# Transposing the first chunk gather by gather, with identity products ahead on TensorE

**Profile.** The page is one execution under the profiler, slowest core; times in us unless marked ns, Lnnn a source line. Parts: engine busy times, 40 slices in busy tenths (PEclk is TensorE's granted clock), DMA queues, the critical chain, the costliest instruction groups (busy, mean ns, idle before and its releaser), DMA issues.

```text
span 384.8 us, 4989 instructions
## 1 busy us (share of the span) xinstructions
PE 366.3 (95%) x1744; PEld 277.9 (72%) x1744; DVE 317.7 (83%) x588; ACT 225.2 (59%) x372; POOL 36.3 (9%) x35
## 2 busy tenths in 40 slices
PE   0989999999999999999999999999999999999995
PEld 0555454556687978657887988875688988888884
DVE  0179999989998999996868899987766567899895
ACT  3215864445436399766543389985326148799990
POOL 5210500000105300001002010010001010010000
PEclk9999999999999999999999999999999999999999
DMA  4590200030000100000010000000010000000002
GB/s 123 188 423 20 56 0 0 3 109 1 2 0 14 43 0 1 2 1 2 0 56 1 2 0 0 0 3 1 0 56 0 2 0 2 0 3 0 0 29 82
DMA packets 4392, 11.76 MB, mean 31 GB/s; under 512 B 1040, under 2 KB 1424, under 8 KB 3984
## 3 DMA queue, kind: packets, MB, share of 16 engines
q1 hardware_dynamic: 3600, 9.34, 6.4%
q0 software_dynamic: 768, 2.11, 2.0%
HBM read 9.35 MB, written 2.10 MB: 30 GB/s over the span
## 4 chain that ended last, share of the span: by engine, by line
PE 81%; issue 8%; DVE 5%; POOL 2%; ACT 1%; DMA 1%; POOLq 0%; DVEq 0%; ACTq 0%
PE pf L1876 16%; PE pa L1876 12%; PE pa L1869 10%; PE pf L2073 10%; PE pf L2053 6%; PE pf L1869 5%; PE pa L1988 5%; PE pa L2073 3%; PE pa L1882 2%; PE pa L1919 2%; PE pf L1988 2%; PE pa L1961 1%; PE pf L2002 1%; PE pf L1882 1%; POOL rs L410 1%
## 5 line engine op out<-in xcount | busy, mean ns | idle before, releaser
L2073 PE MATMUL pf<-wf,ring 128*128 128x256 f32 x192 | 44.0, 380 | 0.0
L2073 PEld LDWEIGHTS pf<-wf,ring 128*128 128x128 f32 x192 | 36.0, 190 | 5.4 <-issue 0.5
L2053 PE MATMUL pf<-w_hi,ring_r 128*128 128x256 f32 x132 | 24.5, 282 | 0.0
L559 ACT ACTIVATE sact<-pf 128x512 f32<-128x512 f32 (+1 forms) x18 | 10.8, 598 | 23.1 <-PE pf L1876 22.9
L1876 PE MATMUL pf<-fx_hi,wup_lo 128*128 128x512 f32 x66 | 21.3, 403 | 0.0
L2053 PE MATMUL pf<-w_lo,ring_r 128*128 128x256 f32 x72 | 20.5, 290 | 0.7 <-DVE ring_r L1235 0.7
L603 ACT ACTIVATE ring<-ring_i 128x512 f32<-128x512 int32 x24 | 14.9, 627 | 10.0 <-DVE ring_i L1292 9.9
L2053 PEld LDWEIGHTS pf<-w_hi,ring_r 128*128 128x128 f32 x132 | 20.7, 188 | 0.0
L1876 PE MATMUL pf<-fx_lo,wup_hi 128*128 128x512 f32 x66 | 20.7, 394 | 0.0
L1876 PE MATMUL pf<-fx_hi,wup_hi 128*128 128x512 f32 x66 | 20.7, 395 | 0.0
L416 POOL TENSOR_TENSOR msz<-msz,vecs 128x4 f32<-128x4 f32 x4 | 4.8, 1200 | 163.5 <-ACT msz L542 163.5
(11 more groups left out here) (297 smaller groups left out, 977.7 us busy)
## 6 DMA issues: line engine op xcount, KB each, us to landing
out<-resid SPq DMA_DIRECT2D x8, 256.0 KB, 2.0
wup_lo_raw<-w_up SPq DMA_DIRECT2D x1, 1408.0 KB, 7.9
wf_lo_raw<-w_f SPq DMA_DIRECT2D x1, 1024.0 KB, 11.3
wf<-w_f SPq DMA_DIRECT2D x1, 1024.0 KB, 4.8
wqkv_lo_raw<-w_qkv SPq DMA_DIRECT2D x1, 768.0 KB, 4.0
w_lo_raw<-w SPq DMA_DIRECT2D x1, 768.0 KB, 9.3
wmix<-w_mix SPq DMA_DIRECT2D x1, 512.0 KB, 5.0
wexp_lo_raw<-w_exp SPq DMA_DIRECT2D x1, 256.0 KB, 2.8
```

Source lines behind the costliest of these rows:

```text
L2053: mm = nc.tensor.matmul(ps[:, c0:c0 + D], x[:, j, cols], w[:, j, :], start=False, stop=(j == UP - 1 and p == 1), skip_group_check=True)
L2073: mm = nc.tensor.matmul(FPS[c][t // 2][:, (t % 2) * D:(t % 2 + 1) * D], F[c].hq[:, g % 4, t * P:(t + 1) * P], wf2[:, g, :], start=(g == 0 ...
```

**Starting point.**

| | before |
|---|---|
| median of 3 runs | 386.36 us |
| the profiled execution's own time | 386.57 us |
| its span | 384.8 us |
| TensorE busy | 366.3 us (95%) |
| VectorE busy | 317.7 us (83%) |
| ScalarE busy | 225.2 us (59%) |
| chain that ended last | TensorE 81%, issue 8%, VectorE 5% |
| mean granted TensorE clock | 0.998 |

**Task.**

```python
base = emb_table[token_ids]; dom = domain_map[token_ids]
out = base
for d in range(8):                      # domain correction
    expanded = base @ W_exp[d].T
    out = out + 0.1 * (expanded @ W_proj[d].T) * (dom == d)[..., None]
h = out
y = layernorm(h)
x = rmsnorm(y, norm1_w)
local = silu(causal_conv4(x)) @ pw_w.T
q, k, v = split(x @ qkv_w.T)            # q, k: elu + 1
o = q * decay_scan(k * v) / sum(q * decay_scan(k))
g = sigmoid(o @ out_gate_w.T + out_gate_b)
attn = (g * o + (1 - g) * v) @ out_proj_w.T
gmix = sigmoid(concat(local, attn) @ gate_w.T)
z = y + gmix * local + (1 - gmix) * attn
h2 = rmsnorm(z, norm2_w)
h = h + z + (silu(h2 @ w1.T) * (h2 @ w2.T)) @ w3.T
h = h + quantised(gelu_pwl(quantised(layernorm(h) @ f1 + b1)) @ f2 + b2)
```

**Modification.** The four gathers of chunk 0 count up four semaphores, one each. On TensorE both calls of `token_in(0, ...)` are replaced by four of `token_tile`, which transposes both halves of one tile as soon as its gather is there. Twelve calls of `keep_warm` are added, each with two products of the identity with itself into a PSUM bank that nothing reads at that time. `domains(1)` moves between the two expansions of chunk 1. In addition the lists of calls of all four engines are put into another order in many places, over the whole kernel; the calls and their instructions stay the same. Cut to its core:

```diff
-        got_rows = [sem(f"got_rows{c}") for c in range(NC)]
+        got_first = [sem(f"got_first{t}") for t in range(TT)]
+        got_rows = [None] + [sem(f"got_rows{c}") for c in range(1, NC)]
...
-                                            bass.IndirectOffsetOnAxis(ap=ids_sb[:, j:j + 1], axis=0)).then_inc(got_rows[c], 16)
+                                            bass.IndirectOffsetOnAxis(ap=ids_sb[:, j:j + 1], axis=0)
+                                            ).then_inc(got_first[t] if c == 0 else got_rows[c], 16)
...
             def doms(c):
-                dve.wait_ge(got_rows[c], 16 * TT)
+                if c == 0:
+                    for t in range(TT):
+                        dve.wait_ge(got_first[t], 16)
+                else:
+                    dve.wait_ge(got_rows[c], 16 * TT)
...
+            def keep_warm(i):
+
+                for _ in range(2):
+                    nc.tensor.matmul(pa[3][:, 0:P], idents[:, :], idents[:, :], start=True, stop=True)
+
...
+            def token_tile(t):
+
+                pe.wait_ge(got_first[t], 16)
+                for m in range(KD):
+                    tr = nc.tensor.transpose(APS[0][m][:, t * P:(t + 1) * P], A[0].base[:, t, m * P:(m + 1) * P], idents[:, :])
+                    if t == TT - 1:
+                        tr.then_inc(baseT_ps, 1)
...
             pe.wait_ge(ld_ident, 16)
             pe.wait_ge(ident16_ok, 1)
-            token_in(0, 0)
-            token_in(0, 1)
+            keep_warm(0)
+            keep_warm(1)
+            keep_warm(2)
+            token_tile(0)
+            keep_warm(3)
+            token_tile(1)
+            keep_warm(4)
+            token_tile(2)
+            token_tile(3)
             domains(0)
+            keep_warm(5)
+            keep_warm(6)
             pe.wait_ge(ld_exp, 16)
             expand(0, 0)
             expand(0, 1)
             token_in(1, 0)
-            domains(1)
+            token_in(1, 1)
             pe.wait_ge(ld_proj, 16)
             correct(0, 0)
             correct(0, 1)
-            token_in(1, 1)
+            keep_warm(7)
+            keep_warm(8)
             expand(1, 0)
+            domains(1)
             expand(1, 1)
+            keep_warm(9)
+            keep_warm(10)
+            keep_warm(11)
             norm_in(0, 0)
             norm_in(0, 1)
```

VectorE's list, as one example of the new order (chunk 0 and 1, attention stage):

```diff
             doms(0)
-            doms(1)
             mask(0, 0)
             mask(0, 1)
             token_add(0, 0)
             token_stats(0, 0)
+            doms(1)
             token_add(0, 1)
...
             mask(1, 1)
-            token_y(0, 0)
-            token_y(0, 1)
+            exp_low_part()
             dve.wait_ge(zeroed, 3)
```

More of the change, by code:

```diff
@@ L429, in _ @@
             token_norm(0)
+            gather(2)
             token_norm(1)
-            gather(2)
             z_root(0)
             token_norm(2)
+            ln2_root(0)
             gather(3)
-            ln2_root(0)
             z_root(1)
@@ L627, in _ @@
             norm_in(0, 1)
-            high_part(wqkv_hi, wqkv_raw, ld_qkv, qkv_hi_ok)
             keys_in(0, 0)
+            keys_exp(0, 0)
+            keys_in(0, 1)
+            keys_exp(0, 1)
+            norm_in(1, 0)
+            norm_in(1, 1)
+            queries_in(0, 0)
+            queries_in(0, 1)
+            values_in(0, 0)
+            queries_exp(0, 0)
+            queries_exp(0, 1)
             conv_tanh(0, 0)
             conv_tanh(0, 1)
[L632 to L638, removed]
-            values_in(0, 1)
[L640 to L646, removed]
+            keys_in(1, 0)
+            high_part(wpw_hi, wpw_raw, ld_pw, pw_hi_ok)
+            values_in(0, 1)
+            keys_in(1, 1)
             keys_exp(1, 0)
             widen(0)
-            high_part(w3_hi, w3_raw, ld_w3, w3_hi_ok)
-            keys_in(1, 1)
+            queries_in(1, 0)
+            local_out(0, 0)
             keys_exp(1, 1)
-            queries_in(1, 0)
+            local_out(0, 1)
+            high_part(wqkv_hi, wqkv_raw, ld_qkv, qkv_hi_ok)
             values_in(1, 0)
-            queries_exp(1, 0)
             act.wait_ge(half_ok, 1)
             gate_tanh(0, 0)
+            queries_exp(1, 0)
             gate_tanh(0, 1)
@@ L706, in _ @@
             keys_exp(2, 0)
+            conv_split(2, 0)
             keys_in(2, 1)
             keys_exp(2, 1)
-            conv_split(2, 0)
+            n_in(0, 0)
+            n_in(0, 1)
             conv_split(2, 1)
-            n_in(0, 0)
             values_in(2, 0)
-            n_in(0, 1)
+            values_in(2, 1)
+            z_square(1, 0)
             queries_in(2, 0)
+            queries_in(2, 1)
             queries_exp(2, 0)
-            values_in(2, 1)
-            queries_in(2, 1)
-            queries_exp(2, 1)
             act.wait_ge(b1s_ok, 2)
             quantised(0, 0)
+            queries_exp(2, 1)
             segment_number(0, 0)
+            quantised(0, 1)
             gelu_left(0, 0)
@@ L737, in _ @@
             gelu_left(0, 2)
             gelu_right(0, 2)
+            gelu_left(0, 3)
+            segment_number(0, 4)
+            gate_tanh(2, 0)
+            hidden_out(0, 2)
+            gate_tanh(2, 1)
             quantised(0, 4)
[L740 to L743, removed]
+            gelu_right(0, 3)
+            segment_number(0, 5)
+            z_square(1, 1)
+            gelu_left(0, 4)
             quantised(0, 5)
-            gelu_left(0, 3)
@@ L761, in _ @@
+            gelu_right(0, 6)
+            mix_tanh(2, 0)
+            quantised(0, 7)
+            mix_tanh(2, 1)
             segment_number(0, 7)
             hidden_out(0, 5)
[L763 to L766, removed]
             gelu_left(0, 7)
+            gelu_right(0, 7)
+            token_in(3, 0)
             z_mean(1)
-            gelu_right(0, 7)
             hidden_out(0, 6)
+            domain_rows(3)
             hidden_out(0, 7)
@@ L811, in _ @@
             segment_number(1, 1)
+            gelu_left(1, 0)
             quantised(1, 1)
-            gelu_left(1, 0)
             gelu_right(1, 0)
             gelu_left(1, 1)
+            segment_number(1, 2)
             gelu_right(1, 1)
-            segment_number(1, 2)
             quantised(1, 2)
+            hidden_out(1, 0)
+            segment_number(1, 3)
+            gelu_left(1, 2)
             quantised(1, 3)
-            segment_number(1, 3)
-            hidden_out(1, 0)
-            gelu_left(1, 2)
+            widen(3)
+            hidden_out(1, 1)
             gelu_right(1, 2)
-            hidden_out(1, 1)
             gelu_left(1, 3)
+            gelu_right(1, 3)
             segment_number(1, 4)
             quantised(1, 4)
[L828 to L831, removed]
             quantised(1, 5)
             segment_number(1, 5)
+            hidden_out(1, 2)
+            gelu_left(1, 4)
             local_out(3, 0)
+            z_square(2, 0)
+            z_square(2, 1)
+            quantised(1, 6)
             local_out(3, 1)
@@ L928, in _ @@
             hidden_out(2, 4)
-            hidden_out(2, 5)
+            quantised(2, 7)
             gelu_left(2, 6)
             gelu_right(2, 6)
+            segment_number(2, 7)
+            quantised(3, 0)
+            hidden_out(2, 5)
+            segment_number(3, 0)
             gelu_left(2, 7)
             gelu_right(2, 7)
-            segment_number(3, 0)
-            quantised(3, 0)
-            segment_number(3, 1)
             gelu_left(3, 0)
             quantised(3, 1)
+            segment_number(3, 1)
+            hidden_out(2, 6)
             gelu_right(3, 0)
[L940 to L943, removed]
             quantised(3, 2)
             segment_number(3, 2)
-            segment_number(3, 3)
+            gelu_left(3, 1)
+            hidden_out(2, 7)
             hidden_out(3, 0)
-            quantised(3, 3)
-            hidden_out(3, 1)
+            gelu_right(3, 1)
             gelu_left(3, 2)
             gelu_right(3, 2)
+            quantised(3, 3)
+            segment_number(3, 3)
+            quantised(3, 4)
+            segment_number(3, 4)
+            hidden_out(3, 1)
+            hidden_out(3, 2)
             gelu_left(3, 3)
             gelu_right(3, 3)
-            quantised(3, 4)
-            segment_number(3, 4)
+            gelu_left(3, 4)
+            gelu_right(3, 4)
             segment_number(3, 5)
-            hidden_out(3, 2)
             quantised(3, 5)
-            gelu_left(3, 4)
+            segment_number(3, 6)
             hidden_out(3, 3)
-            gelu_right(3, 4)
+            quantised(3, 6)
             gelu_left(3, 5)
             gelu_right(3, 5)
-            segment_number(3, 6)
-            quantised(3, 6)
             hidden_out(3, 4)
@@ L1389, in _ @@
             key_scans(0, 1)
+            conv_tap(0, 3, 0)
+            conv_tap(0, 3, 1)
+            keep_ks(0)
+            key_value(0, 0)
             queries(0, 0)
-            key_value(0, 0)
             queries(0, 1)
@@ L1394, in _ @@
             query_keys(0, 1)
```

(262 more changed lines are left out.)

290 lines of the change are left out of this document (131 added, 159 removed).

**Estimate beforehand.** Gathered rows bound the start, TensorE the middle. Earlier transposes 1.4 plus pace 1.1 minus products 0.2 gave about 2.3 us won, plus 0.2 from order: likeliest 383.8 us, range 382.3 to 385.6.

**After the run.** New time over old: 0.9954, so close to no change.

The changed kernel takes 384.41 us (median of 8 runs, 384.35 to 384.93) against 386.17 us (median of 8, 385.56 to 387.02). The ratio is 0.9954, 95% interval 0.9943 to 0.9965: faster by 1.8 us, inside the forecast range. The profiled span went from 384.8 to 382.6 us. (The profiled execution of before took 386.57 us, 0.4 us above its median; that of after, 384.38 us, is typical. This is why the spans differ by more than the medians. Every profile is one execution, so differences of some 0.3 us between two traces can be those of two executions.)

A forecast was written before the change was run, and what follows sets the result against it.

The forecast's parts named there:

- the start bounds the kernel and its gain is kept: Gathered rows bound the start, TensorE the middle; whatever brings TensorE's work forward is kept to the end.
- TensorE starts cold, and the products cure it: First expansion: identity products from about 4 us bring it to nearly full pace, about 0.9 to 1.2 us won.
- the earlier transposes take 1.4 us off the way to the expansion: Start: six of eight transposes run under the later gathers, two behind the last landing; about 1.4 us go.
- the tile-wise transposes have a worth of their own, even with the clock low: Start: if gaps between gathers keep the clock low, only the 1.4 us remain, about 385.0 us.
- the new order adds 0.2 us: Middle, 1.8 us idle: the order can win perhaps 0.4 us or lose as much; taken as 0.2 us won.
- the products behind the domain sums cost 0.2 us: Ahead of the first expansion: four products cost perhaps 0.2 us of the pace gain.
- The late products: Behind the expansions of chunk 1: they fall into the wait for the normalised rows, 1.07 us on VectorE.

The follow-up runs named there:

- the new head alone: Kernel before, old order, plus one semaphore per gather of chunk 0, tile-wise transposes, identity products 0 to 6, ScalarE's weight copy ahead of both token copies: 384.06 us.

**Why the prediction was right, and where its sum was not.**

The main cause of the gain is the pace of TensorE at the start, raised by the identity products. Taken out of the changed kernel, they cost 2.95 us (387.36 against 384.41 us), more than the whole gain; added alone to the kernel before, they won 1.5 us of it (384.84 against 386.34 us). They are wasted work that runs from 4 us on, while TensorE waits for the gathered rows.

- **That the start bounds the kernel and its gain is kept.** Forecast, and so it was. Up to the key products 2.36 us were won in the traces (32.01 to 29.65 us), all of it ahead of the first return product. With the new head alone and the old order behind it the kernel took 384.06 us.
- **That TensorE starts cold, and the products cure it: 0.9 to 1.2 us forecast on the expansion.** It went from 4.64 to 3.67 us, 0.97 less. The eight transposes behind the fourth gather also ran in 1.09 us instead of 1.94 when products alone were added, so the products start the expansion 0.46 us earlier as well. The Trainium skill, page "TensorE: Matmul & The Clock Gate", Part 1, says that "the default state is throttled, and activity releases the throttle"; by that rule, products ahead of the data should quicken what follows, and the traces agree: without products the expansion's weight loads stood 0.85 us apart in its slow part and 0.43 us in its fast one.
- **That the earlier transposes take 1.4 us off the way to the expansion.** The expansion did start 1.39 us earlier, but that the two figures agree is luck: this term was mis-sized, and was three things in one. From kernel to kernel its start fell from 12.39 to 11.93 us with products alone (faster transposes), to 11.46 us with the tile-wise transposes as well (in the new order, weight copy still between), and to 11.00 us when ScalarE's weight copy left its place between the two token copies: some 0.46 us each. The tile-wise transposes, to which the forecast gave all 1.4, bring a third of it. The reason is that only half of the transposes lay ahead of ScalarE's first copy; the other half ran under it. The weight copy stood in the chain of before (0.52 us) and in the diff, and was missed; put back alone, it made the changed kernel 0.6 us slower. The thirds are rough: they come from one execution each, and two kernels with the same calls on TensorE up to the expansion started it at 11.00 and 11.34 us.
- **That the tile-wise transposes have a worth of their own, even with the clock low (385.0 us forecast for that case).** This step failed. Tile-wise transposes alone, without products, gave 386.7 against 386.34 us (ratio 1.0006, 0.9991 to 1.0021), and the changed kernel without products took 387.36 us, slower than before. There the expansion started at 11.25 us instead of 12.39 but took 5.75 us instead of 4.64: more of it ran at the slow pace, since it began earlier and the fast pace came later (its weight loads close up to 0.43 us at about 15.5 us, those of before at 14.7 us). The return product then starts at 18.00 us, as it did before the change. That the kernel ended slower still is not the start's doing: 0.6 us of its loss stand in the traces behind the key products, where the order is the new one.
- **That the new order adds 0.2 us.** It lost 0.35, together with the late products: 384.41 us with both, 384.06 us with the new head alone. So this term was off by 0.55 us, about all of the 0.6 us between the forecast 383.8 and the measured 384.4 us. TensorE's waits behind 30 us are 2.5 us in the first and 1.4 us in the second, and 1.9 us in the kernel before; one of 0.6 us, for a root on GpSimd, stands in the kernels with the new order and not in those with the old.
- **That the products behind the domain sums cost 0.2 us.** They cost nothing that shows: the expansion starts 0.14 us behind the end of ScalarE's second token copy (10.86 and 11.00 us), as it did before (12.26 and 12.39 us).
- **The late products.** Those behind the first expansion have no share in the gain: the kernel with the new head alone has none of them, and was the fastest. From the return product to the key products the traces show 13.98 us with them and without. They fill waits whose end VectorE sets.

Three things stay open. How much the tile-wise transposes are worth beside products was not measured alone: with them and the weight copy moved, in the old order, the kernel took 384.06 us against 384.84 us with products alone, and the copy is worth 0.6 us of this 0.8 where it was measured, in the new order. How late the fast pace comes differs from execution to execution, so how much of the slow 5.75 us is due to the spread transposes is known only roughly. And how far the transposes themselves, apart from the idle time between them, hold the pace down is not separated. The Trainium skill's page "TensorE: Matmul & The Clock Gate", Part 4, says that transpose mode "doesn't count as PE-busy the same way". The runs here, in which eight transposes spread over 3.5 us were followed by an expansion that was slow for 4 us and more, fit that as well as they fit the idle time.

**What to carry to other kernels.**

Where TensorE waits at the start for data, a few products on a constant that is already there, into a PSUM bank that nobody reads, can be worth more than starting the real work early (here 1.5 us against none). They should end before the data land even where the pace rises late: a kernel with more of them began its transposes 1.0 us late in its slowest execution. Starting small pieces of real work as the data trickle in can cost on a cold TensorE as much as it wins. And before giving an interval to the engine that was changed, read the chain through it link by link: here about a third of what was won in it was a weight copy on another engine.

**What the runs showed of the hardware.**

- The granted clock of the profile does not show the slow stretches. In the changed kernel without its products, windows of 11.25 to 15.5 us and beyond (after each engine's busy time comes the granted clock) read

```profile
11.25:15.50 4.25, 4.25 (x5) 1.82 (x6) 0.38 (x1) 0.86 (x2) 1.27 (x5) 1.00 0.26 74
15.50:17.00 1.50, 1.50 (x6) 0.68 (x5) 0.36 (x1) 0.00 (x0) 0.00 (x0) 1.00 0.86 233
```

  1.00 in both, the full level of 2.4 GHz, while the weight loads of like products stood 0.85 us apart in the first and 0.43 in the second: a factor of two, that between the levels of 1.2 and 2.4 GHz. That the slow stretch ran at 1.2 GHz is inferred from this factor; no row shows the level itself. Nor does the slow pace go with DMA traffic, whose share was 0.26 in the slow window and 0.86 in the fast one. The spacing of like instructions has to be read instead.
- What TensorE did in the 8 us ahead costs or wins whole microseconds of a short stretch. The same expansion took 4.64 us in the kernel before, 3.67 us with only products added and 6.34 us with only the transposes spread; in the changed kernel it took 3.67 us, and 5.75 us without its products. Each figure is of one execution.
- The moment at which the pace rises moves. Two kernels with the same calls on TensorE up to the expansion ran the same groups of four product instructions in 0.63 and 0.61 us (at 7.08 and 7.77 us) and in 1.06 us each (at 7.20 and 8.48 us). The same page of the Trainium skill, Part 1, says that the point at which the clock rises varies from run to run; these traces agree.
- Products together with tile-wise transposes went with steady times: the three kernels with both spread over 0.17 to 0.58 us. The two with products and the transposes as one block spread over 1.4 and 1.6 us, about as much as those without products (1.5 us and more). No run here shows what ties the spread to the transposes; that late products delay transposes that come as one block, as in the slowest execution above, is a guess.
